# A graph layer with a mixture of experts on one core: constants made earlier, first expert's weights asked for earlier

## The chip, the cores and the metric

The kernel runs on one core of a Trainium2 chip. A core has five engines with an instruction queue each: TensorE (PE in the profile; PEld are its weight loads), VectorE (DVE), ScalarE (ACT), GpSimd (POOL) and SyncE (SP). They wait for one another by semaphores. Data moves between HBM and the on-chip SBUF by DMAs, which an engine's queue issues: plain ones from SP or ACT, gathers and scatters by an index from GpSimd. The metric is the time of one execution on the device, in microseconds (us), as the median of several runs.

## The reference, cut to what matters

6,250 nodes of 256 features and 100,000 edges. Two graph convolutions run over all edges, linear attention runs beside them, and each node is then sent to its two best of eight experts:

```python
xn = _layernorm(x)
x = x + gnn(xn, edge_index, ...) + mix(xn, ...)       # two layers of W, segment_sum over dst, elu; linear attention
# ffn(_layernorm(x)):
logits = xt @ Wr + br
top_p, top_idx = jax.lax.top_k(softmax(logits), 2)
weights = top_p / top_p.sum(axis=-1, keepdims=True)
xe = xn[None] * ln_g[:, None] + ln_b[:, None]
h = gelu(einsum('end,edh->enh', xe, W1) + b1)          # 8 experts, 256 -> 1024
y = einsum('enh,ehd->end', h, W2) + b2                 # 1024 -> 256
out = (weights * take(y, top_idx)).sum(axis=1)         # x = x + out
```

## The kernel before, in words

The program is a row of stages, each a block of five instruction streams. A block ends with a barrier of all engines, and after the two layers a `retire` clears the semaphores that are no longer used (L85 to L88 of `kernel.py`).

- **Layers 0 and 1.** GpSimd gathers 782 tiles of 128 source rows from HBM (`gathers`, L650), one indirect DMA each. VectorE makes 0/1 matrices (`sel`, L682), TensorE sums the rows of a target with them (L714), VectorE adds the sums to `acc` (L704). In layer 1 a closing part starts before the last edges are done: per tile of 128 nodes TensorE transposes (L767), multiplies by the layer's matrix (L759), VectorE scales and adds (`zz` L792, `hh` L799, `node` L1101) and takes statistics (L1103, bn_stats), and TensorE makes the router's logits (L1152).
- **Routing** ("route" in the names, L1210 to L1401). VectorE goes through one long chain, each instruction waiting for the last: variance and mean of each node (L1296 to L1305), the two largest logits and their one-hot forms (L1329 to L1341), how many nodes each expert has, the expert of each of 56 tiles (`which_i`, L1365), the slot of each node (L1366 to L1380), and at last a table from slot to node (`slot_row`), for which VectorE writes one-hot matrices (L1390 to L1393, seven chunks) and TensorE multiplies them (L1282, 98 matmuls). GpSimd makes the constants that this chain needs when the stage begins (L1227 to L1250; the largest is `places`, 128 x 1792, L1239); the semaphores `f_c` and `f_tags` tell VectorE and TensorE that they are there. ScalarE writes the normalized rows (L1266) and SP stores them to `rows_x` in HBM in seven pieces (L1220), then waits for all of these stores (`f_rows`).
- **Experts** ("ffn", from L1407). 56 tiles of 256 slots, each with one expert. Per tile GpSimd gathers twice 128 rows (L1558) into `xr`, TensorE transposes them (L1606), ScalarE applies the expert's gain and shift (`xe`, L1493, which waits for `load_0` or `load_1`: the first half of the expert's weights and its vectors), VectorE splits `xe` into a high and a low part (`xh` L1515, `xl` L1517), TensorE multiplies by W1 in three products (L1441 to L1443), ScalarE takes gelu (L1502), TensorE multiplies by W2 (L1631, L1633), VectorE adds and scales, GpSimd adds the rows to `out` (L1587).

The weights lie in two sets of buffers, `whl0`/`vec0` for even tiles and `whl1`/`vec1` for odd ones. SP loads them. An expert is four DMAs of 1,024 KB (`w_hi` and `w_lo`, two halves each) and two small ones of vectors. For tiles 0 and 1 this is the first thing that SP does in the experts' stage:

```python
e = sp.value_load(which_i[0:1, bass.ds(n, 1)], ...)      # L1464
if is_first:
    first_half(q, e)        # L1451, L1453
    second_half(q, e)       # L1458, L1460
```

From tile 2 on, a tile loads weights only where its expert is another than that of the tile two before it.

Of the kernel before, what the change touches and what calls it, by code (L numbers as in the profile page):

```python
# [4 lines left out]
F32 = mybir.dt.float32  # L5
# [9 lines left out]
P = 128  # L15
# [57 lines left out]
def gps_layer(nc, x, src, dst, wqkv, wproj, bproj, gw1, gb1, gw2, gb2, wr, br, wide, vectors, out):  # L73
# [19 lines left out]
    def sb(ctx, name, shape, dt=F32):  # L93
        return ctx.enter_context(nc.sbuf_tensor(name, shape, dt))
# [33 lines left out]
    with whole, nc.allow_non_contiguous_dma("a few columns of one word"):  # L128
# [23 lines left out]
        stat_f = sb(acc_ctx, "stat_f", [P, NT, 6])  # L152
        xnv = acc[:, 0:NT * DX].rearrange("p (t d) -> p t d", d=DX)
# [812 lines left out]

        logit_ctx = ExitStack()
        ps_l = logit_ctx.enter_context(nc.psum_tensor("logits", [P, 512], F32))

        with ExitStack() as ph:  # L970
# [18 lines left out]
            with nc.Block() as block:  # L989
# [10 lines left out]
                @block.gpsimd  # L1000
                def _(pool):
                    gathers(pool, 1, rows)

# [165 lines left out]

        with ExitStack() as ph:  # L1170
# [3 lines left out]
            places = sb(ph, "places", [P, P, 2 * XCH], BF16)  # L1174
            code_i = sb(ph, "code_i", [P, NT], I32)
            code_c = sb(ph, "code_c", [P, XIN, 2, XCH], BF16)
# [13 lines left out]
            tri = sb(ph, "trif", [P, P])  # L1190
            tri_b, ones_w = sb(ph, "tri_b", [P, P], BF16), sb(ph, "ones_w", [P, P], BF16)
            rev = sb(ph, "rev", [P, NX])
            keep = sb(ph, "keep", [P, NX, NT])
            dumpp = sb(ph, "dumpp", [P, 2, NT])
            starts = sb(ph, "starts", [1, FT])
# [11 lines left out]
            one8 = sb(ph, "one8", [P, NX])  # L1207
# [4 lines left out]
            with nc.Block() as block:  # L1212
                @block.sync
                def _(sp):

                    sp.dma_start(rows_x[0:1, :], acc[0:1, (BLOCKS - 2) * D:(BLOCKS - 2) * D + DX]).then_inc(sem("f_rows"), 16)
                    sp.wait_ge(sem("f_w"), 3)
                    for c in range(XIN):
                        sp.wait_ge(sem("f_xn2"), (c + 1) * XCH)
                        sp.dma_start(rows_x[1 + c * XCH * P:1 + (c + 1) * XCH * P, :].rearrange("(t p) d -> p t d", p=P),  # L1220
                                     xnv[:, c * XCH:(c + 1) * XCH, :]).then_inc(sem("f_rows"), 16)
                    sp.wait_ge(sem("f_sums"), (XIN + 1) * 16)
                    sp.wait_ge(sem("f_rows"), (XIN + 1) * 16)

                @block.gpsimd
                def _(pool):
                    pool.iota(rev[:, :], pattern=[[-1, NX]], base=NX, channel_multiplier=0,  # L1227
                              allow_small_or_imprecise_dtypes=True).then_inc(sem("f_c"), 1)
                    pool.iota(starts[:, :], pattern=[[TS, FT]], base=0, channel_multiplier=0,
                              allow_small_or_imprecise_dtypes=True).then_inc(sem("f_c"), 1)  # L1230
                    pool.memset(keep[:, :, :], 1.0).then_inc(sem("f_c"), 1)
                    pool.memset(one8[:, :], 1.0).then_inc(sem("f_c"), 1)
                    pool.iota(dumpp[:, :, :], pattern=[[P, 2], [0, NT]], base=DUMP, channel_multiplier=1,
                              allow_small_or_imprecise_dtypes=True).then_inc(sem("f_c"), 1)
                    pool.affine_select(out=tri[:, :], in_=ones[:, :], compare_op=ALU.is_gt, fill=0.0, base=0,
                                       pattern=[[1, P]], channel_multiplier=-1).then_inc(sem("f_c"), 1)
                    pool.memset(ones_w[:, :], 1.0).then_inc(sem("f_c"), 1)
                    pool.iota(code_i[:, :], pattern=[[P, NT]], base=CODE + 1, channel_multiplier=1).then_inc(sem("f_tags"), 1)
                    pool.iota(places[:, :, :], pattern=[[1, P], [0, 2 * XCH]], base=0, channel_multiplier=0,  # L1239
                              allow_small_or_imprecise_dtypes=True).then_inc(sem("f_tags"), 1)  # L1240
                    pool.wait_ge(sem("f_tags"), 2)
                    for j in range(2):
                        pool.tensor_copy(code_c[:, :, j, :].bitcast(U16), code_i[:, :].rearrange("p (c k) -> p c k", k=XCH)
                                         ).then_inc(sem("f_tags"), 1)
                    pool.wait_ge(sem("f_c"), 7)
                    pool.tensor_copy(tri_b[:, :], tri[:, :]).then_inc(sem("f_c"), 1)
                    pool.affine_select(out=keep[:, :, :], in_=keep[:, :, :], compare_op=ALU.not_equal, fill=0.0, base=0,
                                       pattern=[[0, NX], [1, NT]], channel_multiplier=0).then_inc(sem("f_c"), 1)

                    pool.affine_select(out=dumpp[:, :, :], in_=dumpp[:, :, :], compare_op=ALU.is_ge, fill=0.0, base=-N,  # L1250
                                       pattern=[[0, 2], [P, NT]], channel_multiplier=1).then_inc(sem("f_c"), 1)
# [155 lines left out]
        with ExitStack() as ph:  # L1407
            ctx_name[0] = "ffn"
            whl = [sb(ph, f"whl{i}", [P, 2, WIDE], F32R) for i in range(2)]
            wh, wl = [w[:, 0, :] for w in whl], [w[:, 1, :] for w in whl]  # L1410
            vec = [sb(ph, f"vec{i}", [P, SMALL]) for i in range(2)]
# [33 lines left out]
            with nc.Block() as block:  # L1445
                @block.sync
                def _(sp):
                    def first_half(q, e):

                        for to, of in ((wh[q], w_hi), (wl[q], w_lo)):  # L1450
                            sp.dma_start(to[:, 0:O_W2].bitcast(F32), of[:, bass.ds(e * WIDE, O_W2)]  # L1451
                                         ).then_inc(sem(f"load_{q}"), 16)
                        sp.dma_start(vec[q][:, 0:O_B2], vectors[:, bass.ds(e * SMALL, O_B2)]).then_inc(sem(f"load_{q}"), 16)  # L1453

                    def second_half(q, e):

                        for to, of in ((wh[q], w_hi), (wl[q], w_lo)):
                            sp.dma_start(to[:, O_W2:WIDE].bitcast(F32), of[:, bass.ds(e * WIDE + O_W2, WIDE - O_W2)]  # L1458
                                         ).then_inc(sem(f"load_{2 + q}"), 16)
                        sp.dma_start(vec[q][:, O_B2:SMALL], vectors[:, bass.ds(e * SMALL + O_B2, D)]  # L1460
                                     ).then_inc(sem(f"load_{2 + q}"), 16)

                    def one(n, q, is_first, is_last):
                        e = sp.value_load(which_i[0:1, bass.ds(n, 1)], min_val=0, max_val=NX - 1)  # L1464
                        if is_first:
                            first_half(q, e)
                            second_half(q, e)
                        else:
# [4 lines left out]
                            with sp.If(e - was > 0):  # L1473
                                first_half(q, e)
                                sp.wait_ge(sem("e_y"), n - 1)
                                sp.wait_ge(sem("e_yb"), n * 2 - 2)
                                second_half(q, e)
# [121 lines left out]
                def _(t):  # L1599
# [37 lines left out]
                    pairs(t, one)  # L1637

# [38 lines left out]
```

## Time and profile before

| | |
|---|---|
| median of 3 runs | 3284.32 us (3283.47 to 3287.24) |
| the profiled execution, its own time | 3299.18 us |
| its span, first to last instruction | 3297.1 us |
| mean granted clock of TensorE | 0.821 |
| busy: PE, DVE, POOL, ACT | 72%, 53%, 58%, 19% of the span |

A profiled execution takes a little longer than the others (here 15 us, or 0.45%). Times in rows are microseconds from the start of its span. The stages read off the trace: layers 0 and 1 until about 2559, routing until about 2616, experts until the end.

### The profile page before, as it was taken

How to read it: one execution, taken by the hardware profiler on the slowest of the kernel's cores; microseconds unless marked ns; L12 is line 12 of the kernel's file. 1: busy time of each engine (PE TensorE's matmuls, PEld its weight loads, DVE VectorE, ACT ScalarE, POOL GpSimd, SP SyncE). 2: the span in 40 equal slices, each digit the busy share in tenths (PEclk: the TensorE clock that was granted, in tenths of full speed). 3: DMA queues.
4: the chain of work that ended last, by engine and by line, in shares of the span. 5: the costliest groups of instructions: out<-in, count | busy, mean ns of one | idle time of the engine just before them, and what ended most of it. 6: DMA issues, size and time to landing. Idle time of an engine off the chain costs nothing. (4 is left out here: it accounts for less than half of the span.)

```text
span 3297.1 us, 45640 instructions
## 1 busy us (share of the span) xinstructions
PE 2370.9 (72%) x10829; PEld 1769.9 (54%) x10829; DVE 1758.5 (53%) x4368; ACT 625.6 (19%) x1387; POOL 1904.4 (58%) x2057
## 2 busy tenths in 40 slices
PE   3377666767777778456666666666679499999998
PEld 2244444444444457244344444444457399999998
DVE  6144444444444447244544454555568666666666
ACT  2000000000000017000010010101124444444443
POOL 1566666666666661666666666666640155555554
PEclk9777887878878779577777777776889599999999
DMA  6333333333333333444444444544431455555551
GB/s 167 117 91 90 90 91 88 90 90 91 91 90 90 89 89 102 119 137 144 147 132 147 139 140 148 146 147 140 143 107 66 173 172 149 147 149 150 149 150 20
DMA packets 177778, 397.16 MB, mean 120 GB/s; under 512 B 42393, under 2 KB 96442, under 8 KB 169386
## 3 DMA queue, kind: packets, MB, share of 16 engines
q0 software_dynamic: 96800, 233.29, 27.1%
q1 hardware_dynamic: 50798, 103.25, 8.8%
q10 hardware_dynamic: 30012, 58.67, 5.3%
q8 instruction: 69, 1.13, 0.1%
q14 instruction: 99, 0.81, 0.1%
HBM read 322.87 MB, written 74.88 MB: 121 GB/s over the span
## 5 line engine op out<-in xcount | busy, mean ns | idle before, releaser
L650 POOL DMA_INDIRECT rows<-rows_layer,srcs x1564 | 1536.0, 982 | 854.8 <-issue 394.2
L714 PE MATMUL l_bank<-rows,sel 128*128 x3332 | 1182.7, 484 | 594.7 <-issue 242.8
L704 DVE TENSOR_TENSOR acc<-acc,l_bank 128x256 f32 x1666 | 698.9, 419 | 1245.7 <-remote 489.1
L714 PEld LDWEIGHTS l_bank<-rows,sel 128*128 128x128 f32 x3332 | 701.4, 235 | 924.8 <-issue 448.5
L1631 PE MATMUL ps_y<-whl,hhi 128*128 128x512 f32 x896 | 320.8, 398 | 0.0
L1587 POOL DMA_INDIRECT out<-ys,g_sum x112 | 180.7, 1614 | 204.3 <-DVE ys L1543 180.0
L682 DVE TENSOR_TENSOR sel<-iota_n,dloc 128x512 f32<-128x512 f32 x418 | 286.5, 686 | 1.3 <-issue 1.3
L1502 ACT ACTIVATE hr<-ffn_bank,vec 128x256 f32<-128x256 f32 x448 | 212.8, 475 | 380.7 <-PE ffn_bank L1443 338.0
L1441 PE MATMUL ffn_bank<-xh,whl 128*128 128x256 f32 x896 | 252.0, 281 | 2.4 <-DVE xl L1517 2.4
L1442 PE MATMUL ffn_bank<-xl,whl 128*128 128x256 f32 x896 | 251.9, 281 | 0.0
L1443 PE MATMUL ffn_bank<-xh,whl 128*128 128x256 f32 x896 | 251.8, 281 | 0.0
L1633 PE MATMUL ps_y<-whl,hlo 128*128 128x256 f32 x896 | 250.0, 279 | 0.0
L936 PE MATMUL l_bank<-w_qkv,xt 128*128 128x512 f32 (+1 forms) x392 | 197.7, 663 | 65.8 <-issue 55.5
L1526 DVE TENSOR_TENSOR hlo<-hr,hhi 128x256 fp32r<-128x256 f32 x448 | 191.1, 427 | 15.4
L1631 PEld LDWEIGHTS ps_y<-whl,hhi 128*128 128x128 f32 x896 | 168.0, 188 | 37.6
L936 PEld LDWEIGHTS l_bank<-w_qkv,xt 128*128 128x128 f32 x392 | 100.4, 262 | 161.3 <-issue 141.1
L1441 PEld LDWEIGHTS ffn_bank<-xh,whl 128*128 128x128 f32 x896 | 169.5, 189 | 5.3 <-DVE xl L1517 2.8
L1443 PEld LDWEIGHTS ffn_bank<-xh,whl 128*128 128x128 f32 x896 | 169.4, 189 | 0.0
L1442 PEld LDWEIGHTS ffn_bank<-xl,whl 128*128 128x128 f32 x896 | 169.2, 189 | 0.0
L1633 PEld LDWEIGHTS ps_y<-whl,hlo 128*128 128x128 f32 x896 | 168.1, 188 | 0.0
L846 ACT ACTIVATE xt<-l_bank 128x256 f32<-128x256 f32 x49 | 18.8, 383 | 725.4 <-remote 533.1
L1558 POOL DMA_INDIRECT xr<-rows_x,g_row x112 | 114.3, 1021 | 66.1 <-POOL g_row L1554 46.2
(272 smaller groups left out, 2219.3 us busy)
## 6 DMA issues: line engine op xcount, KB each, us to landing
whl<-w_hi SPq DMA_DIRECT2D x32, 1024.0 KB
whl<-w_lo SPq DMA_DIRECT2D x32, 1024.0 KB
rows<-rows_layer,srcs POOLq DMA_INDIRECT x1564
w_qkv<-wide ACTq DMA_DIRECT2D x49, 335.0 KB
w_hi<-whi ACTq DMA_DIRECT2D x49, 335.0 KB
w_lo<-wlo ACTq DMA_DIRECT2D x49, 335.0 KB
rows_x<-acc SPq DMA_DIRECT2D x7, 910.0 KB
rows_layer<-acc SPq DMA_DIRECT2D x7, 896.0 KB, 7.9
```

The source lines that it names most:

```text
L650: pool.indirect_dma_start(rows[:, (n + 1) % ROWS, :], None, table[layer], bass.IndirectOffsetOnAxis(ap=srcs[:, n:n + 1], axis=0)).then_inc ...
L682: v.tensor_tensor(sel[:, s % SELS:s % SELS + FOUR, :], iota_n[:, None, :].to_broadcast([P, FOUR, P]), dloc[:, s:s + FOUR, None].to_broadca ...
L704: v.tensor_tensor(to, to, step_bank(layer, s), ALU.add).wait_op(sem(f"summed{layer}"), s + 1, "sem-ge").then_inc(sem(f"added{layer}"), 1)
L714: t.matmul(step_bank(layer, s), sel[:, s % SELS, :], rows_flat[:, bass.ds(slot * D, D)], start=True, stop=True).wait_op(sem(f"here{layer}" ...
L936: ins = t.matmul(to[:, 0:n], xt[:, c, :], w_qkv[:, c, lo:lo + n], start=(c == 0), stop=(c == KC - 1))
L1441: t.matmul(to, a[0], b[0], start=first, stop=False)
L1442: t.matmul(to, a[0], b[1], start=False, stop=False)
L1443: return t.matmul(to, a[1], b[0], start=False, stop=last)
L1502: a.activation(hr[:, m % 4, :], ps_h[m % 4][:, 0:TS], ACT.Gelu, bias=vec[q][:, O_B1 + m:O_B1 + m + 1]).then_inc(sem("e_g"), 1)
L1526: v.tensor_tensor(hl[q][:, m, :], hr[:, m % 4, :], hh[q][:, m, :].bitcast(F32), ALU.subtract).then_inc(sem("e_hs"), 1)
L1631: t.matmul(ps_y[:, h, :, :], hh[q][:, m, h * P:(h + 1) * P], whl[q][:, :, at], start=(m == 0), stop=False)
L1633: ins = t.matmul(ps_y[:, h, 0, :], hl[q][:, m, h * P:(h + 1) * P], wh[q][:, at], start=False, stop=(m == HC - 1))
```

## The change

Three things are moved. No arithmetic is changed.

1. GpSimd's constants for routing are made in layer 1's block, behind its last gather. The tiles that they are written to now live with `acc`, so they exist in layer 1 (`tri` is called `after` there). The routing stage has no GpSimd stream any more.
2. `whl0` and `vec0` are allocated before the routing stage, at the other end of SBUF. SP loads the first tile's expert into them in the routing stage, behind the stores to `rows_x` and ahead of its wait for those stores.
3. In the experts' stage SP loads nothing for tile 0. For tile 1 it first waits until tile 0's rows have been gathered (`rows_0` at 32), and then loads.

```diff
@@ layer 1
                 @block.gpsimd
                 def _(pool):
                     gathers(pool, 1, rows)
+                    pool.iota(rev[:, :], ...).then_inc(sem("f_c"), 1)
+                    ...
+                    pool.iota(places[:, :, :], pattern=[[1, P], [0, 2 * XCH]], base=0, channel_multiplier=0,
+                              allow_small_or_imprecise_dtypes=True).then_inc(sem("f_tags"), 1)
+                    ...
@@ routing
+        ahead_ctx = ExitStack()
+        whl0 = ahead_ctx.enter_context(nc.sbuf_tensor("whl0", [P, 2, WIDE], F32R, side="right"))
+        vec0 = ahead_ctx.enter_context(nc.sbuf_tensor("vec0", [P, SMALL], F32, side="right"))
...
                     sp.wait_ge(sem("f_sums"), (XIN + 1) * 16)
+                    sp.wait_ge(sem("f_which"), 1)
+                    e = sp.value_load(which_i[0:1, 0:1], min_val=0, max_val=NX - 1)
+                    first_half(sp, 0, whl0, vec0, e)
+                    second_half(sp, 0, whl0, vec0, e)
                     sp.wait_ge(sem("f_rows"), (XIN + 1) * 16)
-
-                @block.gpsimd
-                def _(pool):
-                    pool.iota(rev[:, :], ...).then_inc(sem("f_c"), 1)
-                    ...
@@ experts
                         if is_first:
-                            first_half(q, e)
-                            second_half(q, e)
+                            if q == 1:
+                                sp.wait_ge(sem("rows_0"), 32)
+                                sp.nop(nofuse=True)
+                                first_half(sp, q, whl[q], vec[q], e)
+                                second_half(sp, q, whl[q], vec[q], e)
```

GpSimd's stream between layer 1 and the first expert tile, before: L650 are the gathers, L85 is the `retire` behind layer 1's barrier.

```order
L650 DMA rows<-rows_layer,srcs 128x256 x782
L989 UNCONDITIONAL_BRANCH
L85 ISA x4
L1225 UNCONDITIONAL_BRANCH
L1227 IOTA rev 128x8
...
L1238 IOTA code_i 128x49
L1239 IOTA places 128x1792
L1243 CAST code_c<-code_i 128x7x7 x2
L1246 CAST tri_b<-trif 128x128
L1247 AFFINE_SELECT keep<-keep 128x392
L1250 AFFINE_SELECT dumpp<-dumpp 128x98
L1212 UNCONDITIONAL_BRANCH
```

And the same place now, with the line numbers of the changed file:

```order
L660 DMA rows<-rows_layer,srcs 128x256 x782
L1028 IOTA rev 128x8
...
L1039 IOTA code_i 128x49
L1040 IOTA places 128x1792
L1044 CAST code_c<-code_i 128x7x7 x2
L1047 CAST tri_b<-trif 128x128
L1048 AFFINE_SELECT keep<-keep 128x392
L1051 AFFINE_SELECT dumpp<-dumpp 128x98
L1014 UNCONDITIONAL_BRANCH
L85 ISA x4
```

The thirteen kinds of instruction are the same ones; they now stand ahead of the stage's end and of the `retire`.

SP's stream from the stores of `rows_x` to the first expert tile, before (L1446 is the entry to the experts' stage):

```order
L1216 DMA rows_x<-acc 1x260
L1220 DMA rows_x<-acc 128x7x260 x7
L1212 UNCONDITIONAL_BRANCH
L1446 UNCONDITIONAL_BRANCH
L1464 TENSOR_LOAD which_i
L1464 ISA x2
L1451 ISA
L1451 DMA whl<-w_hi 128x2048
L1451 DMA whl<-w_lo 128x2048
L1453 ISA
L1453 DMA vec<-vectors 128x12
L1458 ISA
```

And now (L1466 is that entry):

```order
L1260 DMA rows_x<-acc 1x260
L1264 DMA rows_x<-acc 128x7x260 x7
L1268 TENSOR_LOAD which_i
...
L980 DMA whl<-w_hi 128x2048
...
L987 DMA whl<-w_lo 128x2048
L989 ISA
L989 DMA vec<-vectors 128x256
L1256 UNCONDITIONAL_BRANCH
L1466 UNCONDITIONAL_BRANCH
```

Tile 0's six DMAs have moved from behind the entry to ahead of it; tile 1's six still stand behind it, with the new wait before them.

## Rows read from the trace of the kernel before

**Rows 1.** The page: busy time of each engine and its share of the span.
```profile
PE 2370.9 (72%) x10829; PEld 1769.9 (54%) x10829; DVE 1758.5 (53%) x4368; ACT 625.6 (19%) x1387; POOL 1904.4 (58%) x2057
```

**Rows 2.** Chain that ended last, where the experts begin: start, us, what.
```profile
2616.32 0.47 SPq L1464
...
2618.38 7.93 DMA vec<-vectors
...
2626.33 1.03 ACT xe L1493 x2
```

**Rows 3.** Timeline of VectorE at the start of routing: start, us, instruction.
```profile
2560.66 0.21 DVE L1301 TENSOR_TENSOR sqf<-sqf,gapf 128x49 f32<-128x49 f32 x1
2560.90 0.21 DVE L1302 TENSOR_SCALAR var_f<-sqf 128x49 f32<-128x49 f32 x1
2561.15 4.52 DVE L1303 TENSOR_SCALAR mean_f<-mean2f 128x49 f32<-128x49 f32 x1
...
2566.06 0.66 DVE L1309 TENSOR_TENSOR route_b<-mean_f,w_sum 128x392 f32<-128x392 f32 x1
2566.76 0.57 DVE L1310 TENSOR_TENSOR lg<-logits,route_b 128x392 f32<-128x392 f32 x1
```

**Rows 4.** Timeline of GpSimd: last gather, then the constants.
```profile
2453.02 0.95 POOL L650 DMA_INDIRECT rows<-rows_layer,srcs  x1 [1.22 <-SPq L672]
2559.67 0.14 POOL L1227 IOTA rev<- 128x8 f32 x1 [105.70 <-POOLq L88]
2560.50 0.28 POOL L1235 TENSOR_SCALAR_AFFINE_SELECT trif<-ones 128x128 f32<-128x128 f32 x1
2561.03 4.59 POOL L1239 IOTA places<- 128x1792 bf16 x1
2566.26 0.90 POOL L1247 TENSOR_SCALAR_AFFINE_SELECT keep<-keep 128x392 f32<-128x392 f32 x1
```

**Rows 5.** Timeline of TensorE: the 98 matmuls at the end of routing.
```profile
2592.78 21.26 PE L1282 MATMUL route_bank<-hi_id,lo_hot 128*128 128x112 bf16 x98 [13.48 <-DVE hi_id L1393]
```

**Rows 6.** Stretches of routing and experts; the last three columns are clock, DMA share, GB/s.
```profile
2579.00:2600.00 21.00, 7.45 (x35) 4.80 (x35) 19.70 (x40) 17.39 (x36) 0.00 (x0) 0.50 0.96 310
2600.00:2616.00 16.00, 13.91 (x66) 8.65 (x64) 11.88 (x18) 0.00 (x0) 0.00 (x0) 0.50 0.00 1
2620.00:2640.00 20.00, 12.53 (x79) 11.63 (x80) 7.51 (x20) 7.12 (x13) 7.36 (x13) 0.71 1.01 410
```

**Rows 7.** Timeline at the start of the experts.
```profile
2618.65 0.95 POOL L1558 DMA_INDIRECT xr<-rows_x,g_row  x1 [0.30 <-issue]
2625.06 1.12 PE L1606 MATMUL ffn_bank<-ident,xr 128*128 128x128 f32 x4 [11.02 <-DMA xr<-rows_x,g_row]
```

**Rows 8.** Timeline at the start of layer 0: first gather and first matmul on its rows.
```profile
94.42 0.95 POOL L650 DMA_INDIRECT rows<-rows_layer,srcs  x1 [31.26 <-POOLq L88]
97.19 1.22 PE L714 MATMUL l_bank<-rows,sel 128*128 x2 [1.97 <-SPq L666]
```

**Rows 9.** Timeline of ScalarE, the second tile's gain and shift.
```profile
2638.07 1.02 ACT L1493 ACTIVATE xe<-ffn_bank,vec 128x256 f32<-128x256 f32 x2 [1.72 <-DMA vec<-vectors]
```

**Rows 10.** Stretches of layer 1's closing part, columns PE, PEld, DVE, ACT, POOL, clock, DMA.
```profile
2436.00:2440.00 4.00, 3.99 (x13) 3.19 (x13) 1.44 (x3) 0.62 (x2) 1.89 (x2) 0.50 0.32 89
2460.00:2480.00 20.00, 19.43 (x124) 16.37 (x124) 18.07 (x47) 8.99 (x27) 0.00 (x0) 1.00 0.24 80
```

**Rows 11.** Timeline of TensorE: the stall ahead of the first of these stretches.
```profile
2434.86 1.22 PE L714 MATMUL l_bank<-rows,sel 128*128 x2 [5.10 <-DVE acc L704]
```

**Rows 12.** Ahead of layer 0: GpSimd's MEMSET and VectorE beside and without it.
```profile
62.42 0.74 POOL L453 MEMSET acc<- 128x768 f32 x1 [39.81 <-PE prep_ps L589]
24.84 4.66 DVE L497 BATCH_NORM_STATS2 stat<-node 128x6 f32<-128x256 f32 x14
58.90 4.34 DVE L497 BATCH_NORM_STATS2 stat<-node 128x6 f32<-128x256 f32 x13
```

**Rows 13.** Waits from 2454 to 2552: who for what, us in total, times, longest.
```profile
DVE acc L704 <- issue: 7.4, 9, 1.5
```

More of the change, by code:

```diff
@@ L152, in gps_layer @@
         stat_f = sb(acc_ctx, "stat_f", [P, NT, 6])
+        places = sb(acc_ctx, "places", [P, P, 2 * XCH], BF16)
+        code_i = sb(acc_ctx, "code_i", [P, NT], I32)
+        code_c = sb(acc_ctx, "code_c", [P, XIN, 2, XCH], BF16)
+        after = sb(acc_ctx, "trif", [P, P])
+        tri_b, ones_w = sb(acc_ctx, "tri_b", [P, P], BF16), sb(acc_ctx, "ones_w", [P, P], BF16)
+        rev = sb(acc_ctx, "rev", [P, NX])
+        keep = sb(acc_ctx, "keep", [P, NX, NT])
+        dumpp = sb(acc_ctx, "dumpp", [P, 2, NT])
+        starts = sb(acc_ctx, "starts", [1, FT])
+        one8 = sb(acc_ctx, "one8", [P, NX])
         xnv = acc[:, 0:NT * DX].rearrange("p (t d) -> p t d", d=DX)
@@ L1002, in _ @@
                     gathers(pool, 1, rows)
+                    pool.iota(rev[:, :], pattern=[[-1, NX]], base=NX, channel_multiplier=0,
+                              allow_small_or_imprecise_dtypes=True).then_inc(sem("f_c"), 1)
+                    pool.iota(starts[:, :], pattern=[[TS, FT]], base=0, channel_multiplier=0,
+                              allow_small_or_imprecise_dtypes=True).then_inc(sem("f_c"), 1)
+                    pool.memset(keep[:, :, :], 1.0).then_inc(sem("f_c"), 1)
+                    pool.memset(one8[:, :], 1.0).then_inc(sem("f_c"), 1)
+                    pool.iota(dumpp[:, :, :], pattern=[[P, 2], [0, NT]], base=DUMP, channel_multiplier=1,
+                              allow_small_or_imprecise_dtypes=True).then_inc(sem("f_c"), 1)
+                    pool.affine_select(out=after[:, :], in_=ones[:, :], compare_op=ALU.is_gt, fill=0.0, base=0,
+                                       pattern=[[1, P]], channel_multiplier=-1).then_inc(sem("f_c"), 1)
+                    pool.memset(ones_w[:, :], 1.0).then_inc(sem("f_c"), 1)
+                    pool.iota(code_i[:, :], pattern=[[P, NT]], base=CODE + 1, channel_multiplier=1).then_inc(sem("f_tags"), 1)
+                    pool.iota(places[:, :, :], pattern=[[1, P], [0, 2 * XCH]], base=0, channel_multiplier=0,
+                              allow_small_or_imprecise_dtypes=True).then_inc(sem("f_tags"), 1)
+                    pool.wait_ge(sem("f_tags"), 2)
+                    for j in range(2):
+                        pool.tensor_copy(code_c[:, :, j, :].bitcast(U16), code_i[:, :].rearrange("p (c k) -> p c k", k=XCH)
+                                         ).then_inc(sem("f_tags"), 1)
+                    pool.wait_ge(sem("f_c"), 7)
+                    pool.tensor_copy(tri_b[:, :], after[:, :]).then_inc(sem("f_c"), 1)
+                    pool.affine_select(out=keep[:, :, :], in_=keep[:, :, :], compare_op=ALU.not_equal, fill=0.0, base=0,
+                                       pattern=[[0, NX], [1, NT]], channel_multiplier=0).then_inc(sem("f_c"), 1)
+                    pool.affine_select(out=dumpp[:, :, :], in_=dumpp[:, :, :], compare_op=ALU.is_ge, fill=0.0, base=-N,
+                                       pattern=[[0, 2], [P, NT]], channel_multiplier=1).then_inc(sem("f_c"), 1)
                 @block.scalar
@@ L1408, in gps_layer @@
             ctx_name[0] = "ffn"
-            whl = [sb(ph, f"whl{i}", [P, 2, WIDE], F32R) for i in range(2)]
+            whl = [whl0, sb(ph, "whl1", [P, 2, WIDE], F32R)]
             wh, wl = [w[:, 0, :] for w in whl], [w[:, 1, :] for w in whl]
-            vec = [sb(ph, f"vec{i}", [P, SMALL]) for i in range(2)]
+            vec = [vec0, sb(ph, "vec1", [P, SMALL])]
             xr = [sb(ph, f"xr{i}", [P, 2, DX]) for i in range(2)]
@@ L1447, in _ @@
                 def _(sp):
[L1448 to L1461, printed above, removed]
                     def one(n, q, is_first, is_last):
```

50 lines of the change are left out of this document (14 added, 36 removed).

## The prediction

> **What bounds the kernel now.** I read the page first: no engine is full over the whole span [rows 1], so a share says nothing here and each stage has to be read by itself. Next the chain that ended last, followed back. From the second matmul of the first expert tile to the end it is TensorE without a gap: 56 tiles, one behind the other, at the full clock. So whatever lets the first expert tile start earlier is kept to the end, microsecond for microsecond. The chain shows how that tile starts [rows 2]: SP reads the expert's number at 2616.32, issues the loads, and ScalarE's `xe` waits for the last DMA of the first half, which lands 7.93 us after its issue. TensorE's transposes are a near second: they start at 2625.06 [rows 7] and end at 2626.18, 0.15 us before `xe` starts at 2626.33. The reader is to see that two things end here almost together, the weights and the gathered rows; taking away the weights alone would give 0.15 us.
>
> Ahead of that lies routing. Its timeline shows VectorE as the chain: each instruction starts as the last one ends, to the last chunk of one-hot matrices, with TensorE's 98 matmuls running beside it and ending at 2614.04 [rows 5]. In this chain one instruction stands out: L1303, a scale of 128x49 numbers, took 4.52 us, its twin of the same form just before it (L1302) 0.21 [rows 3]. GpSimd wrote `places` from 2561.03 to 2565.62 [rows 4], and L1303 ran from 2561.15 to 2565.67. The two engines excluded one another there.
>
> Layer 1's closing part is bound by TensorE: 19.43 us busy in a stretch of 20, with VectorE at 18.07 [rows 10].
>
> **The change, part by part.** (1) *Constants out of routing.* GpSimd is silent there afterwards. L1303 falls from 4.52 to 0.21: 4.31 us. L1309 took 0.66 beside a GpSimd select where the next instruction of its shape took 0.57 [rows 3]: 0.09 more. Everything behind L1303 hangs on VectorE's chain: the sum is 4.40 us. The constants are never late: GpSimd's last gather ends at 2453.97, a hundred microseconds before routing [rows 4].
>
> (2) *Constants in layer 1.* They stand behind the last gather in GpSimd's queue, so no gather waits for them, and behind them stands only the barrier. They take from 2559.67 to 2567.16, without the last small select, so about 7.5 us [rows 4], and would run from 2454 to about 2462, beside a busy VectorE. What they cost it is the question. VectorE's instructions in this stretch are two-input adds, bn_stats, and a two-input compare; none is of L1303's form, one tensor in and a scalar. Rows for such pairs: bn_stats beside GpSimd's MEMSET of 0.74 us took 4.34 / 13 = 0.334 us each, without GpSimd 4.66 / 14 = 0.333 [rows 12]; a two-input instruction (L1301) took 0.21 beside a select on GpSimd from 2560.50 to 2560.78 [rows 3, 4], no more than its neighbours. The lower end is nothing, and a gain is excluded, since VectorE had no GpSimd work beside it there to lose. The upper end is what `places` did to L1303, 4.31 us. These pairs are the nearest ones, so I take 0.2 us; VectorE's spare tenth of the time hides part of it.
>
 The first half agrees with L1303 here; the second speaks against this change, and is a rival below.
>
> (3) *First expert's weights in routing.* Six DMAs go behind the stores to `rows_x` in SP's queue. SP has nothing else to issue there; behind them stands its wait for the stores, which ends the stage for SP. The DMA queues run full until 2600 and then idle, 1 GB/s from 2600 to 2616 [rows 6]. An expert is 4 x 1,024 KB and 0.13 MB of vectors, 4.33 MB; at the 410 GB/s that such loads reached [rows 6] that is 10.6 us, so they land by about 2610.6, 5.7 us before the experts begin at 2616.32. All of these shift together by the 4.40 us. If the stores were slowed by sharing with the loads, they too would be done by 2610.6, still ahead of 2614.04, where the matmuls end [rows 5]. Cost: nothing; the cover is those 16 idle microseconds, and without it each one too many would count in full.
>
> (4) *The first rows without the weights beside them.* Before, the second gather of tile 0 was issued from 2618.65 to 2619.60 and its rows were used at 2625.06 [rows 7], 5.46 us later, while the queues carried the weights at 410 GB/s [rows 6]. In layer 0 the first gather of rows of about the same size (1,024 bytes against 1,040) was issued until 95.37 and used at 97.19 [rows 8]: 1.82 us, on quiet queues, passed on by SP. I take 1.82. The lower end of the gain is 0 (rows no faster), the upper about 4.1, if SP's relay was 0.3 of it (a guess). Then the transposes start at 2619.60 + 1.82 = 2621.42, take 1.12 [rows 7], and `xe` can start 0.05 later at 2622.59, not at 2626.33: 3.74 us. This needs both halves of the change: the weights there, and nothing in the rows' way. What is late next is the split and the first matmul, at the same distance behind `xe` as before, at the same lower clock.
>
> The Trainium skill (DMA: Bandwidth & Descriptors, Anatomy of one DMA — SWDGE (gpsimd) path) has about 2.0 us fixed and the bytes at 436 GB/s, for 133 KB an estimate of 2.3 us. Counted from the end of the issue it would make the gain 3.3 and not 3.74 us.
>
> (5) *Second expert's weights after the rows.* SP issues them at about 2621.5 (before from 2621.33, but behind 4.2 MB). `xe` of tile 1 waited for them until 2638.07 [rows 9] and TensorE did not notice. Now 2.1 MB for the first half and two more gathers of 0.27 MB each need 2.6 MB / 410 GB/s = 6.5 us, so they land near 2629, before tile 1 wants them (2638.07 less 1.72 of waiting, less 3.74: 2632.6). Cost: nothing; were they 5 us later still, TensorE would begin to wait.
>
> The sum: 4.40 + 3.74 - 0.2 = 7.9 us. The profiled execution, 3299.18 us for a span of 3297.1, would become 3291.3. It lies 15 us above the median of the runs; a difference carries over as it is: 3284.3 - 7.9 = 3276.4 us.
>
> **The rivals.** A difference of 0.2%, 6.6 us, is about what a measurement of this kernel can tell from no change; the forecast lies 1.3 us beyond it.
>
> *Reads hold VectorE in layer 1.* By the skill's rule named above, GpSimd's work that reads SBUF shuts out VectorE's adds. As a mechanism here: three selects and three casts, of which the two largest are 0.28 and 0.90 [rows 4]; all of them at most 2.2 us, and TensorE, at 97% busy, cannot make it up. The time would be 3276.4 + 2.0 = 3278.4. L1301 beside the select speaks against it, L1309's 0.09 a little for it. Chance 0.10.
>
> *The rows come no faster.* If it was not the weights that made them 5.46 us late, but the first access to rows just written, only part (1) is left: 3284.3 - 4.4 + 0.2 = 3280.1. For it: layer 0's table had been written long before. Against it: the queues were full. Chance 0.10.
>
> *Layer 1 pays more than routing gets: slower.* If every GpSimd instruction holds VectorE as `places` held L1303, all 7.5 us are lost there, and TensorE stands idle so long that its clock falls. That is priced by the stall of 5.10 us before 2434.86 [rows 11]: behind it the granted clock was 0.50, the 1.2 GHz level, with TensorE busy 3.99 of 4 us [rows 10], until about 2440.4; 5.5 us at half speed are 2.8 lost. Together 7.5 + 2.8 = 10.3 against gains of 8.1: 3286.5. It decides from a loss of 8.1 us on. Against it: bn_stats beside the MEMSET. Chance 0.06.
>
> *Waits that belong to no data.* In layer 1's closing part VectorE waited 7.4 us in nine pieces for nothing that the profile shows [rows 13]. The program's instructions now stand at other addresses and in another order, so such waits can move by some 3 us either way: 3273 to 3280. Chance 0.16.
>
> **How the numbers follow.** The forecast has 0.58, the rivals 0.10, 0.10, 0.06 and 0.16. Faster by over 0.2% (below 3277.7): most of the first, 0.50, and half of the last, 0.08, together 0.58. Slower by over 0.2% (above 3290.9): the tail of the third, and what I did not think of, 0.03. Within: 0.39. The range leaves out the slower case and the edges of the last: 3272.5 to 3281.5, with the gain of 12 at one end (rows at once, nothing lost, 3 us of idle waits gone) and of 3 at the other (rows no faster, 1.6 us lost in layer 1).
>
> **What would show it.** In the changed trace: L1303's successor at about 0.2 us; GpSimd's `places` at about 2455 to 2460 with no VectorE instruction over 0.7 us beside it and TensorE's closing part no longer than before; DMA busy without a gap after `rows_x` for some 10 us and then quiet ahead of the experts; `xr` used under 2.5 us after its gather's issue; `xe` released by TensorE's transposes and not by a DMA; no TensorE gap before tile 1. I would be wrong above all where VectorE shows a long instruction in layer 1, or where `xr` still takes 5 us.

## The result: about 5 us, where 7.9 were forecast

| | changed kernel | kernel before, beside it |
|---|---|---|
| median | 3280.92 us (3275.99 to 3286.02, 14 runs) | 3286.36 us (3278.22 to 3289.31, 14 runs) |
| mean of the 14 | 3280.8 us | 3285.8 us |
| profiled execution, its own time | 3281.17 us | 3299.18 us |
| its span | 3279.4 us | 3297.1 us |

The ratio is 0.9986, with a 95% interval of 0.998 to 0.9993: the change gains some 5 us, 0.14%, which is within the 0.2% and not beyond it as forecast. A second comparison of the same two kernels (e10 below) gave 0.9981 (0.9971 to 0.999).

The two profiled spans differ by 17.7 us, and most of this isn't the change: routing's first instruction (`mean2f`) started at 2559.69 in the trace before and at 2545.94 in the trace after, with layers that do the same work. Over all fourteen profiles of this case, whose layers do the same work too, that start lies anywhere from 2539 to 2575. So the 15 us by which the profiled execution before lay above the median of its runs are no price of profiling either: the changed kernel's lies 0.25 us above its median. Below, therefore, I compare each trace from its own start of routing.

**Routing.** VectorE's timeline at the start of routing, changed kernel; it answers to [rows 3]:

```profile
2547.16 0.19 DVE L1322 TENSOR_SCALAR var_f<-sqf 128x49 f32<-128x49 f32 x1
2547.38 0.19 DVE L1323 TENSOR_SCALAR mean_f<-mean2f 128x49 f32<-128x49 f32 x1
...
2547.90 0.57 DVE L1329 TENSOR_TENSOR route_b<-mean_f,w_sum 128x392 f32<-128x392 f32 x1
```

The scale of 128x49 numbers is back at the time of its neighbour, and L1329 has lost its 0.09. From `mean2f` to the first `g_row` of the experts it was 56.67 us and is 52.12: 4.55 less.

**Layer 1.** GpSimd's timeline behind its last gather, which answers to [rows 4]:

```profile
2438.17 0.95 POOL L660 DMA_INDIRECT rows<-rows_layer,srcs  x1 [1.21 <-SPq L682]
2439.14 0.16 POOL L1028 IOTA rev<- 128x8 f32 x1
...
2439.97 0.28 POOL L1036 TENSOR_SCALAR_AFFINE_SELECT trif<-ones 128x128 f32<-128x128 f32 x1
...
2440.50 4.59 POOL L1040 IOTA places<- 128x1792 bf16 x1
...
2445.97 0.58 POOL L1048 TENSOR_SCALAR_AFFINE_SELECT keep<-keep 128x392 f32<-128x392 f32 x1
```

and VectorE beside it, twice the same instruction, first beside the select and then beside `places`, and a two-input add beside `places`:

```profile
2439.97 0.55 DVE L809 SCALAR_TENSOR_TENSOR hh<-ez,zz 128x256 f32<-128x256 f32 x1
2440.56 0.42 DVE L1151 TENSOR_TENSOR node<-node,hh 128x256 f32<-128x256 f32 x1
...
2442.68 0.42 DVE L809 SCALAR_TENSOR_TENSOR hh<-ez,zz 128x256 f32<-128x256 f32 x1
```

One instruction is longer, by 0.13 us, and it has two tensors in SBUF as inputs while GpSimd reads SBUF for a select. Beside the 4.59 us of `places`, which reads nothing, none is. GpSimd is held as well: the first of its two casts L1044 starts at 2445.16, 0.06 us behind the two-input add `node`, and takes 0.47 us, the second 0.23; in the trace before both took 0.23, in routing. And the select that writes `keep`, 0.90 beside routing's chain [rows 4], takes 0.58 here. TensorE was busy 5.67 of 6 us from 2440 to 2446, at the full clock. The wait that belongs to no data, [rows 13] before, is unchanged to the digit (the table of waits from 2439 to 2540):

```profile
DVE acc L714 <- issue: 7.4, 9, 1.5
```

**Weights and rows.** SP's timeline, with the seven stores to `rows_x`, the first issue for tile 0's expert and the first for tile 1's:

```profile
2561.19 17.32 SPq L1264 DMA_DIRECT2D rows_x<-acc  x7
2579.65 0.38 SPq L980 DMA_DIRECT2D whl<-w_hi  x1
...
2603.24 0.35 SPq L980 DMA_DIRECT2D whl<-w_hi  x1
```

and stretches of the DMA queues, which answer to [rows 6]; the last columns are granted clock, DMA share and GB/s:

```profile
2584.00:2590.00 6.00, 5.96 (x30) 3.77 (x29) 5.67 (x7) 0.00 (x0) 0.00 (x0) 0.50 1.00 412
2590.00:2594.00 4.00, 3.94 (x20) 2.51 (x19) 2.60 (x3) 0.00 (x0) 0.00 (x0) 0.50 0.74 303
2594.00:2598.00 4.00, 1.73 (x9) 0.90 (x7) 1.62 (x7) 0.00 (x0) 0.00 (x0) 0.50 0.00 0
```

The weights are in before 2594, and for the last 4 us ahead of the experts the queues carry nothing. Then the chain that ended last, at the experts' start, to be held against [rows 2]:

```profile
2598.06 0.19 POOL g_row L1562
...
2599.03 1.02 POOL xr L1566
2600.04 0.30 issue
2600.35 2.69 DMA xr<-rows_x,g_row
2603.04 0.05 issue
2603.08 1.13 PE ffn_bank L1614 x4
...
2604.30 1.03 ACT xe L1501 x2
...
2606.56 0.58 PE ffn_bank L1461
```

No `vec<-vectors` stands in it any more: the transposes release `xe`. The second gather was issued until 2601.30 and its rows were used 1.78 us later (5.46 before). From `g_row` to `xe` it is 6.24 us, before 9.97: 3.73 less.

So up to the first product of the experts the change saved 8.28 us (68.90 from `mean2f` before, 60.62 now), a little more than the 8.14 of the forecast's two stages. But from that product to the end the changed kernel takes longer: 672.84 us against 668.51. Here 4.33 us are given back. The chain shows where. Of the kernel before, the transposes for tiles 1 to 5 and for the last tile, 54 behind tile 1:

```profile
2635.85 0.44 PE ffn_bank L1606 x4
...
2647.52 0.44 PE ffn_bank L1606 x4
...
2659.26 0.44 PE ffn_bank L1606 x4
...
2670.94 0.44 PE ffn_bank L1606 x4
...
2682.68 0.44 PE ffn_bank L1606 x4
...
3268.18 0.44 PE ffn_bank L1606 x4
```

and of the changed kernel, for tiles 1 to 6 and the last:

```profile
2614.66 0.44 PE ffn_bank L1614 x4
...
2626.52 0.44 PE ffn_bank L1614 x4
...
2638.26 0.44 PE ffn_bank L1614 x4
...
2650.00 0.44 PE ffn_bank L1614 x4
...
2661.75 0.44 PE ffn_bank L1614 x4
...
2673.60 0.44 PE ffn_bank L1614 x4
...
3250.47 0.44 PE ffn_bank L1614 x4
```

632.33 us became 635.81, so a tile went from 11.710 to 11.774 us on average, 3.48 us over the 54. The tiles are not all alike. Before, 11.68 and 11.74 took turns. Now four lengths recur to the end: 11.85, 11.74, 11.75, 11.75. The other 0.84 lie in tile 0 (7.26 us from its first product to the transposes for tile 1 before, 8.10 now). It isn't the clock that makes the 54 tiles longer, nor a wait that the profile shows. 500 us out of the middle, before:

```profile
2700.00:3200.00 500.00, 500.00 (x3594) 469.64 (x3593) 347.44 (x945) 205.86 (x430) 265.51 (x342) 1.00 0.54 156
```

and after:

```profile
2700.00:3200.00 500.00, 500.00 (x3568) 470.47 (x3567) 342.40 (x930) 202.12 (x423) 261.39 (x339) 1.00 0.53 148
```

Both have TensorE busy throughout at the granted clock 1.00 (2.4 GHz), but 3568 matmuls of the same six lines fit where 3594 did, 0.7% fewer (the trace may miss a few; the tiles' 0.5% are the firmer number). TensorE does the same work a little slower.

### The profile page after: what moved, and what is told of

It is laid out like the page before. It is cut to its first block and busy times, and to the rows that moved or that the text cites. A ratio compares the mean times of both kernels' runs of the same rounds, so it can differ in the third digit from the quotient of the medians.

```text
span 3279.4 us, 45644 instructions
## 1 busy us (share of the span) xinstructions
PE 2355.1 (72%) x10829; PEld 1758.6 (54%) x10829; DVE 1753.7 (53%) x4368; ACT 626.7 (19%) x1387; POOL 1901.4 (58%) x2057
## 5 line engine op out<-in xcount | busy, mean ns | idle before, releaser
L946 PE MATMUL l_bank<-w_qkv,xt 128*128 128x512 f32 (+1 forms) x392 | 172.5, 592 | 51.1 <-issue 40.6
L946 PEld LDWEIGHTS l_bank<-w_qkv,xt 128*128 128x128 f32 x392 | 88.7, 231 | 133.9 <-issue 115.3
```

Of the source, the lines that this page charges most:

```text
L946: ins = t.matmul(to[:, 0:n], xt[:, c, :], w_qkv[:, c, lo:lo + n], start=(c == 0), stop=(c == KC - 1))
```

## The experiments

What the change did to the experts' loop without touching its instructions is the place of its data in SBUF. `whl0` and `vec0` went to the other end, so everything behind them moved down. **Theory A:** the place sets the pace of the products. **Theory B:** the pace depends on something else that the change brought, the instructions' addresses above all, or the traffic of loads. Times below are from each kernel's own profile: from `mean2f` to the end of the span; the 54 tiles from the transposes of tile 1 to those of the last; and a tile, which is the 54th part. Offsets are the start address within a partition, modulo 2,048 bytes, worked out from the order and sizes of the allocations; the shifts from one kernel to another follow from these, while the point that all are counted from is in no run. A row names only what TensorE multiplies: with the activations `vec1`, `xr`, `xe`, `hr` and `ys` move too, and with `whl0` goes `vec0`.

| kernel | `xh`, `xl`, `hhi`, `hlo` | `whl0` | `mean2f` to end | 54 tiles | a tile | ratio to before |
|---|---|---|---|---|---|---|
| before | 1056 | 640 | 737.41 | 632.33 | 11.710 | |
| after | 2016 | 2016 | 733.46 | 635.81 | 11.774 | 0.9986 |
| e1 | 1056 | 640 | 733.44 | 632.41 | 11.711 | 0.9978 |
| e2 | 2016 | 2016 | 737.91 | 635.71 | 11.772 | 1.0001 |
| e3 | 2016 | 2016 | 741.73 | 635.71 | 11.772 | 1.0009 |
| e5 | 2016 | 2016 | 736.94 | 635.71 | 11.772 | |
| e6 | 1056 | 2016 | 730.77 | 633.58 | 11.733 | |
| e7 | 2016 | 640 | 732.87 | 634.99 | 11.759 | |
| e8 | 1056 | 640 | 729.84 | 632.34 | 11.710 | 0.9975 |
| e9 | 0 | 2016 | 730.36 | 632.71 | 11.717 | |
| e10 | 2016 | 2016 | 733.26 | 635.79 | 11.774 | 0.9981 |
| e12 | 1056 | 640 | 729.68 | 632.41 | 11.711 | 0.9977 |
| e11 | 0 | 640 | 731.91 | 634.23 | 11.745 | 0.9981 |
| e13 | 1984 | 2016 | 729.47 | 631.98 | 11.703 | |

`whl1` is at 640 in all of them. Kernels with the same two offsets agree within 0.002 us in the mean of a tile, whatever else differs between them.

**e1, the constants alone.** The weights stay where they were.

```diff
-        whl0 = ahead_ctx.enter_context(nc.sbuf_tensor("whl0", ..., side="right"))
-                    first_half(sp, 0, whl0, vec0, e)       # routing
-                    second_half(sp, 0, whl0, vec0, e)
-            whl = [whl0, sb(ph, "whl1", [P, 2, WIDE], F32R)]
+            whl = [sb(ph, f"whl{i}", [P, 2, WIDE], F32R) for i in range(2)]
-                            if q == 1: sp.wait_ge(sem("rows_0"), 32) ...
+                            first_half(q, e)
+                            second_half(q, e)
```

> Only GpSimd's constants are moved to layer 1; the weights are loaded as before. Theory A (the two gains of the sum are real and what is missing is lost in the experts' loop): routing, from VectorE's first instruction to GpSimd's first row index, falls from 56.7 to 52.3 us, layer 1's VectorE loses under 0.3 us, the experts' tile stays at 11.71 us on average, and the time is 4 us under before. Rival B (layer 1 pays for the constants): VectorE instructions beside the constants are longer by 2 us or more together, and the time is within 2 us of before.

Measured: 3278.13 us (3274.8 to 3282.88, 11 runs) beside 3284.07 of the kernel before, ratio 0.9978 (0.9968 to 0.9989). By the means that is 6.7 us less, plus or minus 2.3, more than the trace accounts for. The trace has routing at 52.15 us and the rows used 5.54 us after their issue. From `mean2f` to the end it is 3.97 us less than before, and with a tile of 11.711 nothing is given back; the rest would have to lie in the layers, whose length differs from profile to profile. From `mean2f` on, the constants alone are worth as much as the whole change (733.44 and 733.46).

**e2, the weights alone.** The constants stay in routing; placement of the experts' buffers, early load and the wait of tile 1 as in the change.

```diff
-                    gathers(pool, 1, rows); pool.iota(rev ...) ... pool.iota(places ...) ...   # layer 1
+                @block.gpsimd                                                                   # routing
+                def _(pool):
+                    pool.iota(rev ...) ... pool.iota(places ...) ...
```

> Only the weights are loaded early (and tile 1's behind the first rows); the constants stay in routing. Theory A: routing stays at 56.7 us, the first matmul of the experts comes 8.5 us after GpSimd's first row index and not 12.2, but a tile of the experts takes 11.77 us and not 11.71, so that 3.4 of the 3.7 us are lost again: the time is within 1 us of before. Rival C (the missing part of the gain was the scatter of the layers): the tile stays at 11.71 us and the time is 3.7 us under before.

Measured: 3285.68 us (3280.06 to 3290.66, 11 runs), ratio 1.0001 (0.9992 to 1.001). The scale took 4.52 us again, `xe` started 6.32 us after `g_row`, so the 3.7 us are there; and 3.4 us are paid in the tiles. This half of the change, with its buffers at this place, is worth nothing.

**e3, the place alone.** The kernel before, with nothing changed but the end of SBUF at which two buffers lie.

```diff
-            whl = [sb(ph, f"whl{i}", [P, 2, WIDE], F32R) for i in range(2)]
-            vec = [sb(ph, f"vec{i}", [P, SMALL]) for i in range(2)]
+            whl0 = ph.enter_context(nc.sbuf_tensor("whl0", [P, 2, WIDE], F32R, side="right"))
+            vec0 = ph.enter_context(nc.sbuf_tensor("vec0", [P, SMALL], F32, side="right"))
+            whl = [whl0, sb(ph, "whl1", [P, 2, WIDE], F32R)]
+            vec = [vec0, sb(ph, "vec1", [P, SMALL])]
```

> The kernel before with nothing changed but where whl0 and vec0 lie: at the other end of SBUF, allocated in the experts' stage; the other buffers of that stage move down with it. Theory A1 (the tile of the experts is longer because its buffers lie elsewhere): a tile takes 11.77 us, the time is 3.4 us above before. Rival A2 (the tile is longer because the program's instructions stand elsewhere, or for the order of SP's loads): the tile stays at 11.71 us and the time is that of before.

Measured: 3288.37 us (3284.24 to 3291.34, 11 runs), ratio 1.0009 (1.0 to 1.0018); the means differ by 3.4 us, as expected. Its chain:

```profile
2621.47 0.44 PE ffn_bank L1608 x4
...
3257.18 0.44 PE ffn_bank L1608 x4
```

That is the changed kernel's tile (11.772), with the instructions and transfers of the kernel before. Theory B falls: neither the instructions' order nor the loads make the tiles longer, the place of the buffers does.

**e5, tile 1's weights at once.** The changed kernel without its new wait.

```diff
                             if q == 1:
-                                sp.wait_ge(sem("rows_0"), 32)
-                                sp.nop(nofuse=True)
                                 first_half(sp, q, whl[q], vec[q], e)
```

> The changed kernel, but SP loads the second tile's weights at once at the stage's start and doesn't wait for the first rows. If it is the weights on the queues that make the first rows late, they are used some 5 us after the issue of their gather ends, as before, and the first matmul comes about 12 us after the first row index; if not, they are used after 1.8 us as in the changed kernel and the first matmul comes after 8.5 us.

Measured: 3285.13 us in its one run. The gather's row in the chain, which was 2.69 in the changed kernel:

```profile
2600.87 6.48 DMA xr<-rows_x,g_row
```

The rows are used 5.58 us after their issue, and `xe` starts 10.03 us after `g_row`. So the rows came late before because weights stood in the queues beside them, whichever expert's they are; the early load alone gives nothing (64.41 us from `mean2f` to the first product, and 64.40 in e1), and the third part of the change is what makes the second worth 3.7 us.

**e6, e7, e9: which place.** One run each. Paddings that are never read shift the buffers behind them: `fill_v` moves everything from `vec1` on by 1,088 bytes, `fill_r` moves `whl0` down by 1,376, `fill_x` moves `xh` and what follows up by 32.

```diff
# e6
+            fill_v = sb(ph, "fill_v", [P, SMALL])                 # ahead of vec1
# e7
+        fill_r = ahead_ctx.enter_context(nc.sbuf_tensor("fill_r", [P, 344], F32, side="right"))   # ahead of whl0
# e9
+            fill_x = sb(ph, "fill_x", [P, 8])                     # ahead of xe
```

> Only the left filler: whl0 lies where it does in the changed kernel, xh, xl, hhi and hlo have their old low address bits. If the moving and stationary activations (xh, xl, hhi, hlo) set the tile's length, both tiles are back at 11.68 and 11.74 us; if whl0 does, the odd tiles (whl1) are unchanged at 11.75 and this kernel's even tiles stay long too.

> Only the right filler: whl0 has its old low address bits, the other buffers lie where they do in the changed kernel. The mirror of the left filler alone: if whl0 sets the length, the even tiles are back at 11.74 us; if the activations do, the tiles stay at 11.75 to 11.85 us, mean 11.77.

> The changed kernel with a filler of 32 bytes ahead of xe, so that xe, xh, xl, hr, hhi and hlo start at a multiple of 2,048 bytes (xh at 2,016 modulo 2,048 in the changed kernel, 1,056 before). If alignment to 64 bytes matters, the tile falls below 11.77 us, perhaps below 11.71; if the low bits play no part it stays at 11.77 us.

Measured: 3297.55, 3302.29 and 3300.27 us; every kernel measured beside these was some 25 us longer too, the one before among them (3310.97), with routing starting at 2565 to 2575, so only the tiles are read. Bringing the activations and their neighbours back to the old offset gives 0.041 of the 0.064 us (e6), bringing `whl0` and `vec0` back 0.015 (e7). Moving `xe` and what follows by 32 bytes (e9) is enough for 0.057. Both places count. Which buffer at them does is not shown, since none was moved by itself.

Tile by tile e6 fits neither of its two expectations. From an odd tile's transposes to the next even one's (in between lie the even tile's products by W2 and then the odd one's by W1) it has 11.78 us, where the kernel before has 11.68, and from even to odd 11.69, before 11.74. From that kernel's offsets only `whl0` and `vec0` are away, which the products of an odd tile by W1 do not read; these still took 5.70 us, from the first to the next transposes, where the same products took 5.64 at the old offsets (before, e8, e12), and those of an even tile by W1, which read `whl0`, took less (5.65 for 5.70). So the address of its own operands does not settle a product's pace.

**e8 and e12, both old offsets.** The same kernel twice, beside e6 and beside the changed kernel itself.

```diff
+        fill_r = ahead_ctx.enter_context(nc.sbuf_tensor("fill_r", [P, 344], F32, side="right"))
         whl0 = ahead_ctx.enter_context(nc.sbuf_tensor("whl0", [P, 2, WIDE], F32R, side="right"))
...
+            fill_v = sb(ph, "fill_v", [P, SMALL])
```

> The changed kernel with two unused fillers: 1,072 bytes on the left where vec0 had stood and 1,376 bytes on the right ahead of whl0, so that every buffer of the experts' stage that TensorE reads has the same address modulo 2,048 bytes as before. Theory A1 (the low bits of the buffers' addresses set how long a tile takes): the tile is back at 11.71 us, the experts take 3.5 us less than in the changed kernel, and the time is 7 to 8 us under before. Rival A3 (it is the distance from one end of SBUF to the other, or a buffer's region): the tile stays at 11.77 us and the time is that of the changed kernel.

> The changed kernel with both paddings of e8. Theory A (the place of the experts' buffers in SBUF sets the pace of their products): tile 11.711, and 3.4 us below the changed kernel of this call, near 8 below the kernel before. Theory B (the tile's length is not what the time lacks, and the two one-chip comparisons differed by chance): no difference to the changed kernel beyond 1 us.

Measured: 3303.34 us (3301.46 to 3306.2, 11 runs) beside 3310.97, ratio 0.9975 (0.9964 to 0.9985); and 3276.02 us (3270.59 to 3282.97, 11 runs) beside 3284.16, ratio 0.9977 (0.9968 to 0.9986). Here is e12's chain, and its 500 us from the middle:

```profile
2612.17 0.44 PE ffn_bank L1616 x4
...
3244.58 0.44 PE ffn_bank L1616 x4
```

```profile
2700.00:3200.00 500.00, 500.00 (x3593) 469.64 (x3592) 347.19 (x946) 206.13 (x430) 265.58 (x341) 1.00 0.53 148
```

The tile of before is back, with `whl0` still at the other end and the loads still early: it isn't the far end that costs, but how the buffers' starts lie modulo 2,048 bytes, or modulo a divisor of it, which nothing here tells apart. Against the kernel before the means differ by 8.2 us in both comparisons, where the forecast's sum was 7.9; from `mean2f` on the traces have 7.6 and 7.7.

**e10, the changed kernel again,** unaltered, measured beside e12.

> The changed kernel unaltered, so that the next two kernels have it beside them on one chip. Both theories: 5 us below the kernel before on that chip (4.0 to 6.0 by the two stages' terms of 4.5 and 3.7 less 3.5 for the tiles), a tile of the experts 11.773 us.

Measured: 3279.64 us (3274.65 to 3282.99, 11 runs), ratio 0.9981 (0.9971 to 0.999). By the means e12 is 2.4 us faster than it (3276.7 against 3279.1, with standard deviations of 3.1 and 2.8 over 11 runs each, so plus or minus 2.6): the times agree with the traces' 3.4, where they hardly tell it from nothing by themselves. The tiles show it.

**e11 and e13: is there a rule?**

```diff
# e11: e9 with e7's padding          # e13: e9 with a larger padding
+ fill_x [P, 8], fill_r [P, 344]     + fill_x [P, 504]
```

> The changed kernel with the split activations at byte offset 0 modulo 2048 (as in e9) and the first slot's weights at 640 (as before the change). Theory A with the two places adding up: e9 had 11.717 with the weights at 2016; bringing them to 640 was worth 0.014 of a tile with activations at 2016 (e7) and 0.026 at 1056 (e8 against e6), so 11.69 to 11.705, and 3.8 to 4.6 us below the changed kernel. If each product waits only for the worse of its two operands: 11.71.

> The changed kernel with the split activations at byte offset 1984 modulo 2048 (a multiple of 64), weights as changed (2016). If what costs is that the address is no multiple of 64 bytes, the tile is that of e9, 11.717; if it is the place just below a multiple of 2048, it stays near the changed kernel's 11.773.

Measured: e11 3277.93 us (3272.49 to 3284.95, 11 runs), ratio 0.9981 (0.9972 to 0.999); e13 3273.16 us in one run. Both tell against simple rules. If the two places added up, e11 had to be faster than e9, and it is slower, 11.745 against 11.717: the pair counts. And e13, 32 bytes *below* the changed kernel's offset, has the shortest tile of all, 11.703. A start on a multiple of 64 bytes would explain e9 and e13, but not that 1056, which is none, beats 0 when `whl0` is at 640 (11.710 against 11.745). That last step rests on where the offsets are counted from, which is worked out and not measured.

The lengths that recur, once the first tiles are past, say more than their mean:

| offsets | kernels | odd tile to even, even to odd |
|---|---|---|
| 1056, 640 | before, e1, e8, e12 | 11.68, 11.74 |
| 2016, 2016 | after, e2, e3, e5, e10 | 11.85, 11.74, 11.75, 11.75 |
| 1056, 2016 | e6 | 11.78, 11.69 |
| 2016, 640 | e7 | 11.76, 11.76 |
| 0, 2016 | e9 | 11.78, 11.65 |
| 0, 640 | e11 | 11.75, 11.74, 11.75, 11.75 |
| 1984, 2016 | e13 | 11.64, 11.77 |

In the changed kernel the stretch of 11.85 and that of 11.75 two tiles later read the same buffers; the products by W2 from `whl0` took 5.74 us in the one and 5.64 in the other. A pace that changes at unchanged addresses depends on what went before as well. The place of the buffers decides which row recurs; by what path is open.

## Why the prediction came out as it did

The mechanism was right at each step that it priced, and one term was missing.

- *Constants out of routing, 4.40.* It was 4.55; L1323 came down to 0.19, where 0.21 was forecast.
- *Layer 1, 0.2 taken between nothing and 4.31.* In the traces that have the constants in layer 1 the last 45 bn_stats of the closing part take 98.85 to 98.95 us, in those that have not 98.74 and 98.76; three traces, of both kinds (e2, e7, e13), are 1.4 longer and are left out. So this part of the change cost 0.14 us, and the changed kernel's trace has an instruction that would make it (0.55 in place of 0.42). A rival remains for these 0.14: the constants' tiles are now allocated ahead of the layers' buffers, which moves those by 7,328 bytes (worked out from the allocations), and every run with the constants in layer 1 has both. The rival "reads hold VectorE" is there in kind, at 0.13 and not at 2.0. The rule of the Trainium skill (SBUF — State Buffer, Who interferes with whom) on reads agrees with more than that instruction: the cast that started behind a two-input add took 0.47 for 0.23, so there it was GpSimd that waited. Beside `keep` it has nothing to say: the VectorE instructions that overlap it have one tensor in SBUF as input. Against it stands one pair: `hh` took its 0.42 although it began during the last select (2446.50 to 2446.78). The rival with the idle clock did not come up at all.
- *Weights in routing for nothing.* They were in before 2594, about 4 us ahead of the experts, not 5.7, and nobody waited. As to time this step held.
- *Rows at once, 3.74.* It was 3.73: used 1.78 us after the issue, where I took 1.82. The Trainium skill (DMA: Bandwidth & Descriptors, Anatomy of one DMA — SWDGE (gpsimd) path) gave an estimate of 2.3 for it; the trace lies below. The rival "rows no faster" falls with this, and e5 shows the cause.
- *Tile 1's weights, nothing.* Its `xe` started at 2615.19 with no wait ahead of it, and TensorE did not stop.
- *The step that failed* is the one on which the sum stood: that "whatever lets the first expert tile start earlier is kept to the end, microsecond for microsecond", "56 tiles, one behind the other, at the full clock". I took the tiles' own length as given. The diff moves two buffers and with them the address of every operand of the experts' 4,480 matmuls, and I gave that no price. It cost 54 times 0.064, 3.5 us; e3 has it alone, and e8 and e12 take it back. How the place comes to make the tiles longer stays open. The rival "waits that belong to no data" had the right suspicion, that a thing at another address costs time without any wait of data, but the wrong object: it spoke of instructions and of layer 1's idle waits, and those are unchanged.
- *Tile 0's 0.84.* "At the full clock" was wrong for its first microseconds. Its products start 0.21 us apart until 4.83 us after the first one, and 0.12 apart from there; before, that was after 2.94 us. The granted clock is 0.50 ahead of it (1.2 GHz) and 1.00 behind it. A microsecond at half speed loses half of one, 0.9 together. Over all traces the rise comes 2.94 to 5.45 us after the first product, 3.9 on average where the rows come late (before, e1, e3, e5) and 4.5 where they come early, which at half speed would make some 0.3 of it the change's. That isn't shown: among the four late ones alone the rise scatters by 1.9 us, and the trace before had the earliest of all. The first product and the rise in the changed kernel's TensorE timeline:

```profile
2606.56 0.58 PE L1461 MATMUL ffn_bank<-xh,whl 128*128 128x256 f32 x1 [2.36 <-DVE xl L1525]
...
2610.99 0.41 PE L1463 MATMUL ffn_bank<-xh,whl 128*128 128x256 f32 x1
2611.21 0.35 PE L1461 MATMUL ffn_bank<-xh,whl 128*128 128x256 f32 x1
2611.39 0.29 PE L1462 MATMUL ffn_bank<-xl,whl 128*128 128x256 f32 x1
2611.51 0.28 PE L1463 MATMUL ffn_bank<-xh,whl 128*128 128x256 f32 x1
```

The account: 4.55 + 3.73 gained, 0.14, 3.48 and perhaps 0.3 lost, 4.4 us. The means of the two comparisons are 5.0 and 5.8, each plus or minus 2.2. The time of 3280.92 lies in the range, but near its end, and not for a reason that the range's ends were made of; the forecast of more than 0.2% did not come true.

## What to carry to other kernels

A buffer that is moved is not free because its loads are hidden: every address behind it moves too, and here a loop bound by TensorE paid 3.5 us. After such a change compare the length of the iterations of the loops that were *not* touched, at the same granted clock and over a whole turn of the lengths that recur, before looking anywhere else; and if it changed, pad the buffers back to their old offsets, which here brought the full 8 us. And a load that is taken out of another's way helps only if nothing else takes its place in the queue (e5).

## What the runs showed of the hardware

- With TensorE busy throughout at clock 1.00, its pace in this loop depended on where the loop's SBUF buffers begin: an expert tile (80 matmuls and 4 transposes) took 11.703 to 11.774 us in the mean over seven pairs of offsets, and the same to 0.002 for the same pair. 32 bytes were worth 0.057 us a tile (e9 against the changed kernel). The best pair seen was 1984 for activations and 2016 for `whl0` (one run).
- Single tiles settle into lengths that recur every two or four tiles, up to 0.13 us apart (e9: 11.78 and 11.65; e13: 11.64 and 11.77), also where the same buffers are read (11.85 and 11.75 in the changed kernel). The mean of a whole turn is what can be compared.
- An iota of 4.59 us on GpSimd stretched no two-input add, two-input scalar instruction or bn_stats of VectorE in any of the eleven traces that have it in layer 1, while it had held a `tensor_scalar` for its whole length [rows 3].
- Where GpSimd read SBUF beside VectorE instructions with two SBUF inputs, the later of the two was longer in some pairs: VectorE's by 0.08 to 0.14 us beside a select of 0.28 (all eleven traces), GpSimd's cast 0.46 to 0.47 for 0.23 (ten of them; in e7, where no such add ran beside it, it took 0.24).
- Gathered rows (1,040 bytes each, 128 of them) were used 1.77 to 1.86 us after the issue ended on quiet queues and 5.42 to 5.58 us with weights beside them, over fourteen traces.
- Layers with the same work ended 2539 to 2575 us from the start, from one profile to the next, far more than this change is worth; a difference of single spans says nothing of a few microseconds.
